# Self attention with distance bias as a phase of its own over 16 batches, scores from stacked bf16 pieces

## The edit

- S3 leaves the loop. A round ends with the feed-forward norms, whose result goes to `mid`. A new phase, `alibi_self`, reads `mid` with all 16 batches at once, and writes `mid3`, which `masked_cross` reads.
- Queries and keys are split into three bf16 pieces each (high, middle, low), written to DRAM and read back as stacks of 96 rows: six pairs of pieces by 16 channels. Rows for the maxima and scores for the exponential both are the bias plus four products of these stacks, one for each head. The fp32 product, `qbd`, `qbdb` and `kTb` go.
- Projection, split and stack of a group of four batches stand between the head groups of the group before. The queue of SyncE writes and reads the stacks, the queries' first.
- The diagonals stay on GpSimd, which also takes one of two subtractions of each split and adds the output bias to x ahead of time; VectorE takes the other subtraction.

```diff
                     for b in range(G):
-                        sync.wait_ge(ln_done, LN["S3"] + b + 1)
+                        sync.wait_ge(ln_done, LN["F2"] + b + 1)
                         sync.dma_start(mid[bass.ds(g * G + b, 1)].rearrange("a t d -> (a t) d"), x[:, b, :]).then_inc(y_out, 16)
 
 
...
@@ -636,8 +605,6 @@
                             chunk = 4 * hg // (L.heads // C)
                             k = kT[:, chunk, b * T:(b + 1) * T] if isinstance(L, Self) else kxT[:, s, chunk, j0:j0 + J]
                             mm(p, k, qbd[:, s, hg * 4 * T:(hg + 1) * 4 * T], start=True, stop=False)
-                            if isinstance(L, Self):
-                                mm(p, identb[0:T, 0:T], alibi[:, 4 * hg:4 * hg + 4, :].rearrange("p h t -> p (h t)"), start=False, stop=False)
                         if j == 0:
                             pe.wait_ge(dshift_made, d + 1)
                         mm(p, negones[:, 0:J], dshift[:, d % 4, :], start=False, stop=True).then_inc(full["pb"], 1)
...
@@ -780,12 +747,6 @@
                     for b in range(G):
                         p = claim("pa", nth("pa", "F2", b))
                         mm(p[0:T, 0:D], qtok[:, b * T:(b + 1) * T], v2[:], start=True, stop=True).then_inc(full["pa"], 1)
-
-                    pe.wait_ge(w_self3, 48)
-                    transpose_x("X3", x, ln_done, [LN["F2"] + b + 1 for b in range(G)], range(G))
-                    wait_xT("X3")
-                    self_project(3, SELF3)
-                    attention(SELF3, 3)
 
...
         nc.all_engine_barrier()
+
+
+STEPS3 = {
+    0: [("turn", 0)], 1: [("query", 0)], 2: [("query", 1)], 3: [("key", 0)], 4: [("querymid", 0), ("key", 1)], 6: [("keymid", 0)],
+    7: [("val", 0)], 8: [("val", 1)], 10: [("val", 2)], 11: [("val", 3)],
+}
+LEAD3 = 3
+
+
+def beside3(b, hg):
+
+    found = []
+    bb, hh = divmod(4 * b + hg + LEAD3, 4)
+    if bb < B:
+        found.append(("rows", bb, hh))
+    if hg > 0 and b > 0:
+        found.append(("out", b - 1, hg - 1))
+    if hg == 0 and b > 1:
+        found.append(("norm", b - 2, 0))
+    g = b // G + 1
+    if g < B // G:
+        for name, i in STEPS3.get(4 * (b % G) + hg, []):
+            found.append((name, g * G + i, 0) if name == "val" else (name, g, i))
+    return found
...
+        x, xb, xT = sb("x", [T, B, D]), sb("xb", [T, 2, D]), sb("xT", [128, C, GT])
+        kpieces, krest = sb("kpieces", [128, C, 3, GT], BF16), sb("krest", [128, C, GT])
+        qpieces, qrest = sb("qpieces", [128, C, 3, GT], BF16), sb("qrest", [128, C, GT])
+        kstack, qstack = sb("kstack", [96, 2, 16, GT], BF16), sb("qstack", [96, 2, 16, GT], BF16)
+        v16 = sb("v16", [T, 2 * G, 16, 32])
...
+        with nc.Block() as block:
+            @block.tensor
+            def _(pe):
+                mm = nc.tensor.matmul
+
...
+                def rows(b, hg):
+                    g, t0 = b // G, b % G * T
+                    if b % G == 0 and hg == 0:
+                        pe.wait_ge(qstack_in[g % 2], 96 * (g // 2 + 1))
+                        pe.wait_ge(kstack_in[g % 2], 48 * (g // 2 + 1))
+                    p, signal = claim("pa", ("rows", b, hg))
+                    mm(p[0:T, 0:GT], identb[:], alibi[:, head_group(hg), :].rearrange("p h t -> p (h t)"), start=True, stop=True)
+                    for u in range(4):
+                        h = 4 * hg + u
+                        last = mm(p[0:T, u * T:(u + 1) * T], qstack[:, g % 2, h, t0:t0 + T], kstack[:, g % 2, h, t0:t0 + T],
+                                  start=False, stop=True, skip_group_check=True)
+                    last.then_inc(signal, 1)
+
+                def scores(b, hg):
+                    g, t0, d = b // G, b % G * T, 4 * b + hg
+                    p, signal = claim("pb", ("scores", b, hg))
+                    mm(p[0:T, 0:GT], identb[:], alibi[:, head_group(hg), :].rearrange("p h t -> p (h t)"), start=True, stop=True)
+                    for u in range(4):
+                        h = 4 * hg + u
+                        mm(p[0:T, u * T:(u + 1) * T], kstack[:, g % 2, h, t0:t0 + T], qstack[:, g % 2, h, t0:t0 + T],
+                           start=False, stop=True, skip_group_check=True)
+                    pe.wait_ge(dshift_made, d + 1)
+                    mm(p[0:T, 0:GT], negones[:], dshift[:, d % 4, :], start=False, stop=True, skip_group_check=True).then_inc(signal, 1)
+
...
+                    for i in range(C):
+                        project(name, 0, i, 128 * i + (D if name == "key" else 0))
+                for b in range(G):
+                    val(b)
+                pe.wait_ge(alibi_in, 48)
+                pe.wait_ge(consts_made, 2)
+                for hg in range(LEAD3):
+                    rows(0, hg)
+                for u in range(4 * B):
+                    scores(u // 4, u % 4)
+                    do(beside3(u // 4, u % 4))
+                    if u > 0:
+                        times_v((u - 1) // 4, (u - 1) % 4)
+                times_v(B - 1, 3)
+                for i in range(3):
...
+            @block.sync
+            def _(sync):
+                def stack(g, pieces, low, to_dram, landed, dram, dst, order):
+                    sync.wait_ge(low, g + 1)
+                    if g >= 1:
+                        sync.wait_ge(landed[(g - 1) % 2], 16 * len(order) * ((g - 1) // 2 + 1))
+                    sync.dma_start(dram.rearrange("c s p t -> p c s t"), pieces[:]).then_inc(to_dram, 16)
+                    if g >= 2:
+                        wait_full(sync, ("scores", G * (g - 1) - 1, 3))
+                    sync.wait_ge(to_dram, 16 * (g + 1))
+                    dst_rows = dst[:, g % 2].rearrange("p (c h) t -> p c (h t)", c=C)
+                    rows = dram.rearrange("c s (d h) t -> (s d) c (h t)", h=8)
+                    for r0, piece, n in order:
+                        sync.dma_start(dst_rows[16 * r0:16 * (r0 + n)], rows[16 * piece:16 * (piece + n)]).then_inc(landed[g % 2], 16)
+
+                for g in range(B // G):
+                    sync.dma_start(x[:, g * G:g * G + G], src[g * G:g * G + G].rearrange("b t d -> t b d")).then_inc(x_in, 16)
+                for g in range(B // G):
+                    stack(g, qpieces, q_low, qp_out, qstack_in, qp, qstack, [(0, 0, 1), (1, 0, 1), (2, 0, 1), (3, 1, 1), (4, 1, 1), (5, 2, 1)])
+                    stack(g, kpieces, k_low, kp_out, kstack_in, kp, kstack, [(0, 0, 3), (3, 0, 2), (5, 0, 1)])
...
+                def do(steps):
+                    for name, b, i in steps:
+                        if name == "turn":
+                            wait_full(act, ("turn", b, 0))
+                            fn(xT[:, 0, :], bank_of(("turn", b, 0))[:, 0:GT], ACT.Copy).then_inc(done_of(("turn", b, 0)), 1)
+                        elif name == "query":
+                            wait_full(act, ("query", b, i))
+                            if b > 0 and i == 0:
+                                act.wait_ge(qp_out, 16 * b)
+                            fn(qpieces[:, i, 0, :], bank_of(("query", b, i))[:, 0:GT], ACT.Identity, bias=bqk[:, i:i + 1]).then_inc(q_high, 1)
+                        elif name == "key":
+                            wait_full(act, ("key", b, i))
+                            if b > 0 and i == 0:
+                                act.wait_ge(kp_out, 16 * b)
+                            fn(kpieces[:, i, 0, :], bank_of(("key", b, i))[:, 0:GT], ACT.Identity, bias=bqk[:, 2 + i:3 + i]).then_inc(k_high, 1)
+                        elif name == "querymid":
+                            for c in range(C):
+                                wait_done(act, ("query", b, c))
+                            fn(qpieces[:, :, 1, :], qrest[:], ACT.Copy).then_inc(q_mid, 1)
+                        elif name == "keymid":
+                            for c in range(C):
+                                wait_done(act, ("key", b, c))
+                            fn(kpieces[:, :, 1, :], krest[:], ACT.Copy).then_inc(k_mid, 1)
+                        elif name == "norm" and b > 0:
+                            store(b - 1)
...
+            @block.gpsimd
+            def _(pool):
+                steps = [0]
+
+                def diagonal(b, hg):
+                    d = 4 * b + hg
+                    if d >= 4:
+                        wait_full(pool, ("scores", (d - 4) // 4, (d - 4) % 4))
+                    wait_done(pool, ("rows", b, hg))
+                    i3 = ident[0:T, 0:T].unsqueeze(1).broadcast_to([T, 4, T])
+                    m = shift[:, b % 2, head_group(hg)].unsqueeze(2).broadcast_to([T, 4, T])
+                    nc.gpsimd.tensor_tensor(dshift[:, d % 4, :].rearrange("p (h t) -> p h t", h=4), i3, m, ALU.mult).then_inc(dshift_made, 1)
...
+                def biased(b):
+                    if b >= 2:
+                        wait_done(pool, ("out", b - 2, 2))
+                    nc.gpsimd.tensor_tensor(xb[:, b % 2, :], x[:, b, :], bo[:], ALU.add).then_inc(xb_made, 1)
+
```

(134 more changed lines are left out.)

232 lines of the change are left out of this document (227 added, 5 removed).

## The program it belongs to

```python
qkv = x @ qkv_w.T + qkv_b
qkv = qkv.reshape(batch, seq_len, N_HEADS, 3 * D_HEAD).transpose(0, 2, 1, 3)
q, k, v = jnp.split(qkv, 3, axis=-1)
scores = jnp.einsum('bhid,bhjd->bhij', q, k) / scale
scores = scores + _alibi_bias(N_HEADS, seq_len, M_SLOPE, x.dtype)[None]
attn = jax.nn.softmax(scores, axis=-1)
out = jnp.einsum('bhij,bhjd->bhid', attn, v)
out = out.transpose(0, 2, 1, 3).reshape(batch, seq_len, d_model)
return out @ out_w.T + out_b
...
x = _layernorm(x + _L0_attn_ref(...))
x = _layernorm(x + _L0_xattn_ref(...))
x = _layernorm(x + _L0_ffn_ref(...))
x = _layernorm(x + _L1_attn_ref(x, L1_attn_qkv_w, L1_attn_qkv_b, L1_attn_out_w, L1_attn_out_b), axis=-1)
x = _layernorm(x + _L1_xattn_ref(...))
x = _layernorm(x + _L1_ffn_ref(...))
```

## Baseline

| | before |
|---|---|
| time, median of 3 runs | 1808.45 us (1807.97 to 1810.37) |
| time of the profiled execution | 1797.86 us |
| its span | 1796.0 us |
| PE busy | 1510.0 us (84%) |
| PEld busy | 1050.1 us (58%) |
| DVE busy | 899.2 us (50%) |
| ACT busy | 596.0 us (33%) |
| POOL busy | 481.7 us (27%) |

### One profiled run, no edit

How to read it: one execution, slowest core, us unless ns; L and a number is a source line. 1 busy time by engine, 2 the same in 40 slices (tenths; PEclk the granted TensorE clock), 3 DMA queues, 4 the chain that set the end, 5 groups by cost and what they waited for, 6 DMA issues and landing times. The chain is left out here.

```text
span 1796.0 us, 29574 instructions
## 1 busy us (share of the span) xinstructions
PE 1510.0 (84%) x11690; PEld 1050.1 (58%) x11690; DVE 899.2 (50%) x1930; ACT 596.0 (33%) x1154; POOL 481.7 (27%) x594
## 2 busy tenths in 40 slices
PE   4979785888877898877798856999999969999998
PEld 2645444545445454445454433656556669999998
DVE  4644363653454652654652753555555535444446
ACT  1223221222221233221232213545454534444442
POOL 1432151432240431331431422323232211111112
PEclk8899996999886998886998867989898979999999
DMA  7200006000006000005000037656563221000101
GB/s 187 36 16 2 0 9 97 7 16 1 0 11 95 7 17 1 1 24 82 13 11 1 3 96 146 125 110 122 108 134 87 49 100 36 36 25 24 36 1 38
DMA packets 66977, 85.74 MB, mean 48 GB/s; under 512 B 6531, under 2 KB 60210, under 8 KB 66582
## 3 DMA queue, kind: packets, MB, share of 16 engines
q1 hardware_dynamic: 63172, 78.04, 20.8%
q10 hardware_dynamic: 3666, 5.75, 1.0%
HBM read 62.40 MB, written 21.18 MB: 47 GB/s over the span
## 5 line engine op out<-in xcount | busy, mean ns | idle before, releaser
L913 POOL TENSOR_TENSOR dshift<-ident,shift 100x400 bf16<-100x400 f32 x160 | 174.0, 1097 | 424.8 <-DVE shift L1105 275.8
L840 ACT ACTIVATE pT<-pb 100x400 f32<-100x400 f32 (+2 forms) x224 | 112.6, 504 | 319.2 <-PE pb L643 319.2
L1685 DVE TENSOR_REDUCE c_shift<-c_pa 100x1 f32<-100x361 f32 x256 | 133.6, 529 | 100.2 <-PE c_pa L1413 97.6
L2082 DVE TENSOR_TENSOR m_hid_lo<-m_hid,m_hid_hi 128x400 fp32r<-128x400 f32 x144 | 95.3, 661 | 172.6 <-ACT m_hid_hi L1968 167.6
L1616 ACT ACTIVATE c_pT<-c_pb,c_colbias 128x400 f32<-128x400 f32 (+1 forms) x192 | 114.0, 594 | 114.6 <-PE c_pb L1425 114.3
L1914 PE MATMUL m_down<-m_w_hi,m_hid_hi 128*128 128x256 f32 (+1 forms) x468 | 131.0, 280 | 0.7 <-DVE m_hid_lo L2082 0.7
L1914 PE MATMUL m_down<-m_w_hi,m_hid_lo 128*128 128x256 f32 (+1 forms) x468 | 130.8, 279 | 0.0
L1914 PE MATMUL m_down<-m_w_lo,m_hid_hi 128*128 128x256 f32 (+1 forms) x468 | 130.7, 279 | 0.0
L1964 ACT ACTIVATE m_hid<-m_up 128x400 f32<-128x400 f32 x144 | 72.7, 506 | 167.0 <-PE m_up L1902 164.0
L1980 POOL TENSOR_TENSOR m_w_lo<-m_raw,m_w_hi 128x1024 fp32r<-128x1024 f32 x18 | 43.2, 2403 | 260.2 <-ACT m_w_hi L1951 260.2
L1413 PE MATMUL c_pa<-c_kstack,c_qstack 97*100 97x361 bf16 x256 | 88.3, 350 | 24.3 <-DMA c_qstack<-c_qp 16.0
(11 more groups left out here) (227 smaller groups left out, 3340.9 us busy)
## 6 DMA issues: line engine op xcount, KB each, us to landing
m_raw<-in_experts SPq DMA_DIRECT2D x18, 512.0 KB, 3.5
c_kp<-c_kpieces SPq DMA_DIRECT2D x16, 543.0 KB, 4.1
c_kstack<-c_kp SPq DMA_DIRECT2D x16, 543.0 KB, 5.6
c_kstack<-c_kp SPq DMA_DIRECT2D x16, 362.0 KB, 7.2
union<-q_pieces SPq DMA_DIRECT2D x24, 200.0 KB, 7.2
kstack<-k_pieces SPq DMA_DIRECT2D x24, 200.0 KB, 7.3
c_qstack<-c_qp SPq DMA_DIRECT2D x24, 200.0 KB, 6.9
c_cT<-in_ctxT SPq DMA_DIRECT2D x16, 270.8 KB, 6.0
```

The costliest lines, as they stand in the source:

```text
L840: fn(dst, src, ACT.Exp, scale=scale).then_inc(done["pb"], 1)
L913: nc.gpsimd.tensor_tensor(dst, i3, m, ALU.mult).then_inc(dshift_made, 1)
L1685: v.tensor_reduce(shift[:, b % 2, h:h + 1], bank_of(("head", b, h))[0:T, 0:S], AX, ALU.max).then_inc(done["pa"], 1)
L2082: v.tensor_tensor(hid_lo[:, e % 2, f, g * GT:(g + 1) * GT], hid[:, n % 3, :], hid_hi[:, e % 2, f, g * GT:(g + 1) * GT].bitcast(F32), ALU.s ...
```

## Timing with the edit

Change in run time: +0.94%.

The changed kernel took 1818.86 us (median of 7 runs, 1817.68 to 1831.4) against 1807.97 us before on the same chip: ratio 1.0094, 95% interval 1.0059 to 1.013. It is slower. Some executions fall into a slower state, and the ratios are worked out from the others, so they are not the quotient of the two medians, which is 1.006 here. In the profiled execution the time is 1818.86 us and the span 1817.2 us, 21.2 us longer than before.

What follows compares the result with a forecast made beforehand. It took TensorE to bound the attention at the end of each loop round. Terms: -244 + 148 + 46 + 14 + 10 = -26 us, giving 1782 us, range 1755 to 1812.

Steps and rivals of the forecast that it cites:

- four rounds lose the attention: Loop: with the distance-bias attention gone from the end of each round, four rounds get 244 us shorter.
- the head groups in the new phase: New phase: four batch groups of head groups with transposes and projections, 39 us each, less about 8, cost 148 us.
- its unhidden start: New phase's start: loads, projection, split, DRAM write and reload come one after another, taking 46 us with the diagonal.
- its end: New phase's end, from the last head group to the next phase: costs 14 us once.
- late stacks: New phase: each later group's stacks land a little late for maxima taken three head groups ahead; 10 us for three groups.
- A round loses 61 us: Loop round's end: of 65.1 us between first projection and next transposes, about 4 us stays, so some 61 us goes.
- A head group falls from 1.84 us to 1.26: New phase: the 0.92 us fp32 pair goes and four bf16 products taking 0.34 us come, 0.58 us less per head group.
- The strongest way to a slower kernel: New phase: key stack some 10 us late per later group, GpSimd's diagonals holding head groups at 2.8 us; 1825 us; slower 0.14.

## Afterwards

### Why the prediction was wrong

**The main cause.** The change is slower because three times in the new phase TensorE waits about 10 us for the stacks of the next four batches and then works up to 10 us at half clock. With those waits taken away and all DMA traffic kept, the kernel took 0.9872 of the time before (1775.2 against 1799.4 us), 24 us less, where the changed kernel took 1.0094 and, measured again, 1.014 of it. The stage from the phase's first product for the maxima of the scores to the next phase's first DMA took 150.1 us without the waits and 193.5 with them; 30.1 us of the difference is idle time, 13.3 us the slower clock.

**What it forecast.** 1782 us, 26 us faster, from -244 us (four rounds lose the attention) + 148 (the head groups in the new phase) + 46 (its unhidden start) + 14 (its end) + 10 (late stacks).

- *A round loses 61 us.* Right at this place. From the feed-forward's last products to the next round's transposes it was 73.8 us in rounds 1 and 3 (71.2 in round 2) and is 12.7 us.
- *A head group falls from 1.84 us to 1.26.* Nearly right: 1.32 us. With the transposes and projections between, the head groups and the end of the phase took 150 us without the waits, and 148 + 14 us were forecast, 12 too many. GpSimd and VectorE were said to stay just below TensorE; they were busy for 88 and 91 us of those 150.
- *Late stacks: 10 us for three groups.* This is the step that failed. It named the place and guessed the size, where the waits took 30.1 us; it should have been a sum. A group writes 2 x 0.6 MB of pieces and loads 2 x 1.2 MB. In the changed kernel they flowed at 128 to 152 GB/s once the loads ran, so 3.6 MB need some 26 us (3.6 / 0.14), and from the first write at 894.54 to the first product of the next group at 920.71 it was 26.2 us. TensorE used up its other work at 911. The trace before had both a rate and the chain: DMA moved 134 GB/s between 1090 and 1180 us, where the masked cross attention loads its stacks, and SyncE's queue shows there the query write, the query loads, the key write and the key loads:

```profile
1146.47 0.38 SPq L1531 DMA_DIRECT2D c_qp<-c_qpieces  x1
1149.85 2.64 SPq L1537 DMA_DIRECT2D c_qstack<-c_qp  x6
1152.59 0.38 SPq L1516 DMA_DIRECT2D c_kp<-c_kpieces  x1
...
1163.62 0.30 SPq L1523 DMA_DIRECT2D c_kstack<-c_kp  x1
```

From the query write to the first key load it is 17.2 us there, and 16.8 in the new phase.

With 1.2 MB and five of nine loads less for the last two groups and the order of steps kept, the time from a group's first write to the next group's first product fell from 26.2 and 26.4 us to 19.2 and 18.6, and the waits fell from 9.5 and 9.7 us to 2.4 and 1.9. So the loads set most of the delay; extended in a line to no bytes at all, these times leave about 4 us (an estimate from 26.3 us for 3.6 MB and 18.9 for 2.4). Whether bytes or the number of loads count was not separated. The order matters little: with the key write ahead of the query loads the waits only fell to 7.7 to 9.3 us.
- *The clock.* The sum had no term for it, and this failed too. After every one of the waits the 400-column product took 0.54 us for 9 to 10 us on end, together 13.3 us of TensorE's time; in a second execution, where one of the three slow stretches lasted only 4.5 us, 10.7 us. The Trainium skill, TensorE: Matmul & The Clock Gate, section "HAM oscillation — how this bites in real kernels", describes just this, a wait for DMA after which TensorE starts cold, every time. This trace agrees, with 0.54 us beside 0.33, three times in the phase.
- *The start, 46 us from the first load.* It took 53.4 us: x and the weights took 16.1 us of it (first load to first transposes).
- *The strongest way to a slower kernel*, at 1825 us, had two parts: a key stack 10 us late in each group, and head groups held at 2.8 us by GpSimd's diagonals. The first is what happened. The second is not: a diagonal took 0.85 us, and without the waits TensorE was idle for only 7.1 us of 150. That 1825 comes near the measured time is luck, since the clock, which it did not have, took the place of the diagonals. A slower kernel was given 0.14; the late key stack should have been the sum's own case.

In the profiled executions the span grew by 21.2 us where a fall of 26 was forecast, some 47 us of error. The waits are 20 of it, the clock 13, the start 7, the phases behind the new one 6, the loop 12, and the head groups and the end give 12 back.

The 6 and the 12 us lie outside the phase. The loop saved 232 us up to the next phase's first DMA, not 244, and the phases after it took 5.9 us longer, in the same code; round 4 alone took 10 us longer from its first transposes to the feed-forward's last products (199.4 against 189.1 us), at a granted clock of 0.81 where 0.87 was granted before. In six executions with identical loop code the phase began anywhere from 818 to 845 us. What decides the clock there was not tried.

**Not shown.** Whether the start's 53 us could be hidden, and what a faster layout of the stacks in DRAM would bring, was not tried.

### What to carry to other kernels

When operands make a round trip through DRAM beside the compute, add up the bytes of write and reload, divide by the rate that a similar transfer shows in the trace, and set that against the time from the last byte made to the first byte needed; here a changed order on the queue moved the result by 0.1 to 2.5 us in some 26. A wait that recurs can cost more than its length, and shortening it may leave the rest of its cost standing: behind most of the 10 us waits three head groups ran at half clock, and with two waits cut to 2.4 and 1.9 us TensorE's busy time in the stage stayed at 156 us, where it was 143 without any. When a total differs from its twin by half a per cent, or meets a forecast, compare the window of the changed phase before believing a mechanism: of 26.8 us gained by halving loads, 11.8 lay in that window.

### What the runs showed of the hardware

- A wait of 2.44 us was followed by about 10 us at the 1.2 GHz level (0.55 us for the 400-column product), as one of 9.5 us was. Behind one of 1.88 us the first products ran at the 2.4 GHz level (0.34 us), and 1.7 us after its end the clock fell for 6.3 us (0.57 us). A wait of 8.98 us was followed by only 4.5 us at the lower level. Without any wait in the stage its granted clock was 0.97 and PE's busy time 143.0 us; with the waits 0.84 and 156.3 us.
- 1.2 MB reloads of bf16 rows from DRAM into 16 to 48 partitions a transfer ran, with the pieces' writes among them, at 128 to 152 GB/s; the DMA share was 0.67 at 128 GB/s, 0.92 at 152 and, with both writes ahead of the loads, 1.04 at 134. The Trainium skill, DMA: Bandwidth & Descriptors, section "Bandwidth", has 341 GB/s for a 1 MB load over 128 partitions, issued from GpSimd; for this shape and queue the measurement decides.
- 7.2 MB of loads and 3.6 MB of writes beside the head groups changed their pace by 0.4 us in 150.
